# Second layer's projections in units of four tiles with split operands

**Profile.** How to read it: one execution, slowest core, us unless ns; L and a number is a source line. 1 busy time by engine, 2 the same in 40 slices (tenths; PEclk the granted TensorE clock), 3 DMA queues, 4 the chain that set the end, 5 groups by cost and what they waited for, 6 DMA issues and landing times.

```text
span 886.8 us, 21329 instructions
## 1 busy us (share of the span) xinstructions
PE 790.1 (89%) x6524; PEld 702.3 (79%) x6524; DVE 599.0 (68%) x1538; ACT 413.3 (47%) x1104; POOL 419.1 (47%) x514
## 2 busy tenths in 40 slices
PE   6999999999999999996999978777678648999993
PEld 5888749999999999995999976555456536898883
DVE  5878865666666666774777767878697516766761
ACT  5445255444444444442545555556553425534530
POOL 3766761443444444966888811111110152566425
PEclk9999999999999999998999987989888869999997
DMA  8777422333343334525666633444444383576424
GB/s 269 238 246 271 158 71 76 114 119 116 114 128 102 115 120 128 160 85 172 198 193 203 199 116 91 117 122 126 112 124 108 60 274 115 132 184 133 78 24 48
DMA packets 158389, 123.19 MB, mean 139 GB/s; under 512 B 51298, under 2 KB 148578, under 8 KB 158308
## 3 DMA queue, kind: packets, MB, share of 16 engines
q1 hardware_dynamic: 145444, 96.34, 36.1%
q0 software_dynamic: 12288, 25.31, 11.8%
q10 hardware_dynamic: 576, 0.52, 0.2%
HBM read 68.77 MB, written 40.76 MB: 124 GB/s over the span
## 4 chain that ended last, share of the span: by engine, by line
PE 72%; SPq 8%; DVE 6%; issue 5%; DMA 3%; POOL 2%; ACT 1%; DVEq 1%; POOLq 0%; ACTq 0%
PE bank L843 14%; PE banks L861 11%; PE bank L1068 10%; PE bank L901 7%; SPq L594 5%; PE banks L1084 4%; PE banks L717 4%; PE bank L724 3%; PE banks L771 2%; PE banks L782 2%; PE bank L830 2%; PE bank L910 2%; PE banks L910 2%; PE banks L916 1%; SPq L587 1%
## 5 line engine op out<-in xcount | busy, mean ns | idle before, releaser
L843 PE MATMUL bank<-rw,rt 128*128 128x128 f32 x1136 | 138.7, 276 | 0.9 <-ACT rw L1168 0.6
L843 PEld LDWEIGHTS bank<-rw,rt 128*128 128x128 f32 x1136 | 132.5, 192 | 1.8 <-issue 1.3
L861 PE MATMUL banks<-r_split,rt_split 128*128 x852 | 118.8, 289 | 0.1
L861 PEld LDWEIGHTS banks<-r_split,rt_split 128*128 128x128 f32 x852 | 106.1, 190 | 0.3 <-issue 0.3
L1977 POOL TENSOR_TENSOR rw<-r,rw 128x128 f32<-128x128 f32 x64 | 41.8, 654 | 135.5 <-DMA rw<-in_sin_q 135.5
L1068 PE MATMUL bank<-r_split 128*128 128x512 f32 x384 | 91.9, 400 | 6.0 <-issue 3.2
L1068 PEld LDWEIGHTS bank<-r_split 128*128 128x128 f32 x384 | 73.9, 194 | 22.0 <-issue 6.6
L2026 POOL TENSOR_TENSOR rw<-rw 128x256 f32<-128x256 f32 x32 | 24.0, 753 | 140.2 <-ACT rw L1271 138.1
L1588 DVE TENSOR_TENSOR rt_split<-rw,rt_split 128x512 fp32r<-128x512 f32 x71 | 54.7, 771 | 49.4 <-ACT rt_split L1219 49.4
L1965 POOL DMA_INDIRECT rows_by_expert<-rw,slots x64 | 66.3, 1037 | 36.1 <-DVE slots L1479 19.6
L1582 DVE TENSOR_TENSOR rw<-rw 128x512 f32<-128x512 f32 x71 | 54.1, 762 | 41.4 <-ACT rw L1213 41.1
(11 more groups left out here) (248 smaller groups left out, 1690.6 us busy)
## 6 DMA issues: line engine op xcount, KB each, us to landing
rw<-rows_by_expert SPq DMA_DIRECT2D x71, 128.0 KB, 2.1
results_by_slot<-rw SPq DMA_DIRECT2D x71, 128.0 KB, 2.1
r<-in_w SPq DMA_DIRECT2D x16, 512.0 KB, 4.7
rw<-r SPq DMA_DIRECT2D x32, 256.0 KB, 2.7
rt<-in_w SPq DMA_DIRECT2D x8, 1024.0 KB, 6.1
rw<-in_x SPq DMA_DIRECT2D x16, 256.0 KB, 3.3
rw<-in_sin_q SPq DMA_DIRECT2D x32, 128.0 KB, 2.6
rw<-x_layer SPq DMA_DIRECT2D x32, 128.0 KB, 2.2
```

The costliest lines, as they stand in the source:

```text
L843: last = pe.matmul(bank[1 + t % 2][:, k * P:(k + 1) * P], c_w1[:, t % 2, c, k * P:(k + 1) * P], c_xT[:, t % 2, c, :], start=c == 0, stop=c ...
L861: last = pe.matmul(bank[6 + t % 2][:, 0:D], h[:, t % XB, c, :], w[:, ds(e2, 1), o + c * D:o + (c + 1) * D], start=n == 0, stop=n == 3 * HC ...
```

**Starting point.**

| | before |
|---|---|
| median of 3 runs (lowest to highest), us | 888.79 (884.32 to 889.42) |
| the profiled execution: its own time, span, us | 888.57, 886.8 |
| matmuls of queries and keys, first and last start, us | 414.6 to 521.2 |
| last scores, in the chain of waits, us | 522.32 to 522.68 |
| 450 to 500 us: PE, DVE, ACT, POOL busy; granted clock | 50.0, 39.2, 26.1, 42.6 us; 1.00 |
| 500 to 550 us: the same | 42.3, 36.5, 25.7, 12.6 us; 0.82 |
| in the stage, one gather on POOL, one add of the output bias | 1044 ns, 746 ns |
| one combine of 256 columns on DVE (first, second) | 492 ns, 496 ns |
| one copy of a transposed tile on ACT (256 columns); of a group of 128 with bias | 383 ns, 374 ns |

**Reference program.**

```python
x = x + attn0(layernorm(x)) + ffn0(layernorm(x))      # ffn0: top 2 of 8 experts, weights w_f
xn = layernorm(x)
q, k, v = xn @ Wq + bq, xn @ Wk + bk, xn @ Wv + bv    # layer 1: blocks of 64, 8 heads
scores = (xn @ Wg.T).T                                # 8 experts choose 512 tokens each
x = x + (softmax(q @ k.T / sqrt(32)) @ v) @ Wo + bo + ffn1(xn, scores)
```

**Modification.** The stage goes by units: two of two tiles, six of four, two of two. The activations and the weights are each split into a high part (rounded to the format that TensorE takes in one pass) and a low part (the rest), and each product is three matmuls: high by high, high by low, low by high. Queries and keys run 512 columns at a time; values and scores are one matmul of 264 columns. The weights are split during the first layer's experts, once the buffers they share are free. ScalarE normalises. POOL does nothing but gathers, up to eight tiles ahead. The sum x is stored without the output bias, which POOL adds in block attention.

```diff
+        wqkv0_s, wq1_hi = sb_twice("wqkv0", [P, DC, KVR + D])
+        wqkv1_s, wq1_lo = sb_twice("wqkv1", [P, DC, 3 * D + E])
...
+        UNITS = [(0, 2), (2, 2)] + [(t, 4) for t in range(4, NT - 4, 4)] + [(NT - 4, 2), (NT - 2, 2)]
+        NU = len(UNITS)
+        DB = 8
...
+            def transpose_unit(u):
+                t0, n, b, _ = unit(u)
+                pe.wait_ge(xn_r, NT + t0 + n)
+                pe.wait_ge(xlo_d, DC * u)
+                for c in range(DC):
+                    for i in range(n):
+                        last = pe.transpose(bank[c][:, i * P:(i + 1) * P], d_xn[:, t0 % DB + i, c * P:(c + 1) * P],
+                                            ident[:, :])
+                    last.then_inc(aT_ps, 1)
+            def queries_keys(u):
+                t0, n, _, _ = unit(u)
+                if u == 0:
+                    pe.wait_ge(wq1_r, 2)
+                pe.wait_ge(xlo_d, DC * (u + 1))
+                for j in range(2 * DC):
+                    if 4 * u + j >= 2:
+                        pe.wait_ge(qk1_sb, 4 * u + j - 1)
+                    k = 0
+                    for c in range(DC):
+                        for w, x in ((wq1_hi, d_hi), (wq1_hi, d_lo), (wq1_lo, d_hi)):
+                            last = pe.matmul(bank[2 + j % 2][:, 0:n * P], w[:, c, j * P:(j + 1) * P],
+                                             x[:, u % 2, c, 0:n * P], start=k == 0, stop=k == 3 * DC - 1)
+                            k += 1
                     last.then_inc(qk1_ps, 1)
-                if in_range(s, NT):
-                    transpose_x(sd, s, d_xn)
-                if s.at_least(1) and in_range(s.back(1), NT):
-                    if b.at_least(2):
-                        pe.wait_ge(v1_sb, b.t - 1)
+            def values_scores(u):
+                t0, n, _, _ = unit(u)
+                if u == 0:
+                    pe.wait_ge(ao_sb, NT)
+                else:
+                    pe.wait_ge(sc_kept, u - (1 if u > 1 and UNITS[u][1] + UNITS[u - 1][1] == 4 and t0 % 4 else 0))
+                for i in range(n):
+                    k = 0
                     for c in range(DC):
-                        last = pe.matmul(bank[3 + b.par][:, 0:D], xT[:, c, :], wqkv1_s[:, c, 2 * D:3 * D],
-                                         start=c == 0, stop=c == DC - 1)
-                    last.then_inc(v1_ps, 1)
-                    if b.at_least(1):
-                        pe.wait_ge(sc_sb, b.t)
-                    for c in range(DC):
-                        last = pe.matmul(bank[5][:, 0:E], xT[:, c, :], wg1_s[:, c, :], start=c == 0, stop=c == DC - 1)
-                    last.then_inc(sc_ps, 1)
-            for t in range(4):
-                step_d(Step(t // 2, t % 2))
-            with pe.Fori(2, NT // 2) as m:
-                for par in range(2):
-                    step_d(Step(m, par))
-            step_d(Step(NT // 2, 0))
+                        for x, w in ((d_hi, wq1_hi), (d_hi, wq1_lo), (d_lo, wq1_hi)):
+                            last = pe.matmul(bank[4 + (t0 + i) % 4][:, 0:D + E], x[:, u % 2, c, i * P:(i + 1) * P],
+                                             w[:, c, 2 * D:3 * D + E], start=k == 0, stop=k == 3 * DC - 1)
+                            k += 1
+                last.then_inc(v1_ps, 1)
+            transpose_unit(0)
+            for u in range(NU):
+                queries_keys(u)
+                if u + 1 < NU:
+                    transpose_unit(u + 1)
+                values_scores(u)
...
+                if t == 10:
+                    act.wait_ge(consts_b, 16 * 6)
+                    act.activation(wq1_hi[:, :, :], wqkv1_s[:, :, :], ACT.Copy).then_inc(wq1_r, 1)
+            def keep_queries_keys(u):
+                t0, n, _, _ = unit(u)
+                for j in range(2 * DC):
+                    act.wait_ge(qk1_ps, 4 * u + j + 1)
+                    act.activation(qk_all[:, j, t0 * P:(t0 + n) * P], bank[2 + j % 2][:, 0:n * P], ACT.Identity,
+                                   bias=bqk1_s[:, j:j + 1]).then_inc(qk1_sb, 1)
+            def high_xT(u):
+                t0, n, _, _ = unit(u)
+                if u >= 2:
+                    act.wait_ge(v1_ps, u - 1)
+                for c in range(DC):
+                    act.wait_ge(aT_ps, NT + DC * u + c + 1)
+                    act.activation(d_hi[:, u % 2, c, 0:n * P], bank[c][:, 0:n * P], ACT.Copy).then_inc(aT_sb, 1)
+            def normal_unit(u):
+                t0, n, b, _ = unit(u)
+                act.wait_ge(mom_r, NT + t0 + n)
+                if u >= 2:
+                    act.wait_ge(rs_r, NT + u - 1)
+                act.activation(d_sd[:, u % 2, 0:n], d_mv[:, u % 2, 0:n, 1], ACT.Sqrt, bias=eps_c[:, :]).then_inc(std_r, 1)
+                act.wait_ge(nm_r, NPR + u + 1)
+                for v in range(units_done(t0 + n - 1 - DB)):
+                    act.wait_ge(sd.xn_out[v % 2], 16 * (v // 2 + 1))
+                    act.wait_ge(aT_ps, NT + DC * (v + 1))
+                for i in range(n):
+                    act.activation(d_xn[:, t0 % DB + i, :], d_x[:, t0 % DB + i, :], ACT.Identity,
+                                   bias=d_nm[:, u % 2, i:i + 1], scale=d_rs[:, u % 2, i:i + 1]).then_inc(xn_r, 1)
+            for u in range(NU + 2):
+                if u >= 2:
+                    keep_queries_keys(u - 2)
+                if 1 <= u < NU + 1:
+                    high_xT(u - 1)
+                if u < NU:
+                    normal_unit(u)
...
+                if t == 12:
+                    dve.wait_ge(wq1_r, 1)
+                    dve.tensor_tensor(wq1_lo[:, :, :], wqkv1_s[:, :, :], wq1_hi[:, :, :].bitcast(F32), ALU.subtract)\
+                       .then_inc(wq1_r, 1)
...
+            def combine(u, t):
+                dve.wait_ge(xg_in[u % 4], 16 * (len(range(u % 4, ST0, XB)) + u // 4 + 1))
+                dve.wait_ge(dy_in[t % 4], 32 * (t // 4 + 1))
+                x_t = d_x[:, t % DB, :]
+                d_y = d_y4[t // 4 % 2][:, t % 4, :, :]
+                mark(dve.scalar_tensor_tensor(x_t, d_y[:, 0, :], top_w[:, 0, t:t + 1], x_t, ALU.mult, ALU.add))
                 marked()
-                dve.scalar_tensor_tensor(d_x[:, i, :], d_y[:, i, 1, :], top_w[:, 1, t:t + 1], d_x[:, i, :],
-                                         ALU.mult, ALU.add).then_inc(x1_r, 1)
-            def step_d(s):
-                if in_range(s, NT):
-                    combine(s.t)
-                    dve.wait_ge(x1_r, s.t + 1)
-                    mark(dve.bn_stats(d_st[:, s.par, :], d_x[:, s.t % XB, :]))
-                    if not s.at_least(2):
-                        marked()
-                        moments(sd, s, d_st, d_mv)
-                if s.at_least(2) and in_range(s.back(2), NT):
-                    b = s.back(2)
-                    dve.wait_ge(v1_ps, b.t + 1)
-                    if in_range(s, NT):
-                        marked()
-                    dve.tensor_tensor(r2[:, ds(b.t * D, D)], bank[3 + b.par][:, 0:D], bv1_s[:, :], ALU.add)\
-                       .then_inc(v1_sb, 1)
-                    if in_range(s, NT):
-                        moments(sd, s, d_st, d_mv)
-                    dve.wait_ge(sc_sb, b.t + 1)
-                    dve.tensor_copy(sc_all[:, :, ds(b.t, 1)], d_sc[:, b.par, :].unsqueeze(2)).then_inc(sc_kept, 1)
-                if in_range(s, NT):
-                    normalise(sd, s, d_x[:, s.t % XB, :], d_mv, d_sd, d_rs, d_xn)
-            for t in range(NT + 2):
-                step_d(Step(t // 2, t % 2))
-            dve.wait_ge(sc_kept, NT)
+                dve.scalar_tensor_tensor(x_t, d_y[:, 1, :], top_w[:, 1, t:t + 1], x_t, ALU.mult, ALU.add).then_inc(x1_r, 1)
+                dve.wait_ge(x1_r, t + 1)
+                mark(dve.bn_stats(d_st[:, u % 2, t - UNITS[u][0], :], x_t))
+            def moments_unit(u):
+                t0, n, _, _ = unit(u)
+                marked()
+                if u >= 2:
+                    dve.wait_ge(nm_r, NPR + u - 1)
+                    dve.wait_ge(std_r, NT + u - 1)
+                for i in range(n):
+                    dve.bn_aggr(d_mv[:, u % 2, i, :], d_st[:, u % 2, i, :]).then_inc(mom_r, 1)
+            def low_xT(u):
+                t0, n, _, _ = unit(u)
+                for c in range(DC):
+                    dve.wait_ge(aT_sb, NT + DC * u + c + 1)
+                    if c == 0 and u >= 2:
+                        dve.wait_ge(v1_ps, u - 1)
+                    dve.tensor_tensor(d_lo[:, u % 2, c, 0:n * P], bank[c][:, 0:n * P],
+                                      d_hi[:, u % 2, c, 0:n * P].bitcast(F32), ALU.subtract).then_inc(xlo_d, 1)
+            def scale_unit(u):
+                t0, n, _, _ = unit(u)
+                dve.wait_ge(std_r, NT + u + 1)
+                if u >= 2:
+                    dve.wait_ge(xn_r, NT + UNITS[u - 2][0] + UNITS[u - 2][1])
+                dve.reciprocal(d_rs[:, u % 2, 0:n], d_sd[:, u % 2, 0:n]).then_inc(rs_r, 1)
+                dve.wait_ge(rs_r, NT + u + 1)
```

(203 more changed lines are left out.)

**Forecast.** The projections were taken to be bound by a loop through ScalarE's order and TensorE's two banks: five periods of 12.6 us (63 us) plus small units and drain, from 415.1 to 523.4 us, as before. Forecast 889 us, range 878 to 899.

**Effect.** Run time went up by 2.2%.

| | before | after |
|---|---|---|
| median, us (lowest to highest) | 887.74 (884.32 to 889.42, 10 runs) | 906.56 (904.3 to 911.61, 10 runs) |
| span of the profiled execution, us | 886.8 | 908.0 |
| last start of the experts' matmuls (second product, layer one), us | 399.8 | 400.4 |
| first comparison of the search, where block attention begins, us | 523.9 | 536.1 |
| first expert matmul of the second layer, us | 726.2 | 747.1 |

The kernel is slower: ratio 1.0221, 95% interval 1.0199 to 1.0244. The spans differ by 21.2 us. Subtracting the marks one from the next: 0.6 us up to the last matmuls of the first layer's experts, 11.6 more up to the first comparison, 8.7 in block attention (202.3 us before, 211.0 after), and 0.3 behind it. So there are two losses, in two stages.

A forecast was written before the change was run, and what follows sets the result against it.

The forecast's parts named there:

- the matmuls behind the wait: Projection loop, queries and keys: the last two groups, after TensorE stalls for its two banks, were put at 2.7 us.
- the bias add: Block attention: POOL's add of the output bias was said to hide in POOL's idle time, with no cost given.
- The loop: Projections: from VectorE's low parts of one unit to the next, through ScalarE's order and TensorE's two banks, 12.6 us.
- TensorE's lighter work: Projections: TensorE's own work per four tiles was to fall from 13.2 us to 10 us.
- VectorE's 10.7 us a unit: Projections, if ScalarE's order were no stall: stage some 16 us earlier, kernel 873 us; faster by over 1% had chance 0.18.
- the other terms: Loop: low parts 1.55, combining 3.1, moments, root and scale 1.6, kept group 0.6, transposes 0.7, kept group and high part 0.8.
- The four normalisations: Projection loop: ScalarE's normalising of one unit of four tiles, put at 1.6 us.
- A clock somewhat below full adds little: Projections: a TensorE clock somewhat below full was said to add little; no size was given.
- Start and small units: Projections: units of two tiles at 8.7 and 10.2 us at the start, 11.1 and 8.8 at the end, drain 6.5.
- The first low part: Start of the projections: VectorE's first low part at 415.1 us, from which the stage was to end at 523.4.
- The weights' split: First layer's experts: splitting the weights was said to hide there; no size was given.
- The slower rival of the forecast: Projections: idling TensorE's clock halves, its 3.4 us in the loop double, some 20 us more, 909 us; slower by over 1%: 0.17.

**Why the prediction was wrong.**

The forecast was 889 us within 878 to 899; the kernel took 906.56 us, against 887.74 before.

The main cause of the slowdown is the order written for ScalarE in the projections. It keeps a unit's queries and keys only after it has normalised the next unit, while TensorE has two banks for four groups and so waits after the second group. The twelve matmuls behind that wait then run at half clock. With the first two groups kept ahead of the normalisation, and nothing else moved, the kernel took 883.35 us instead of 906.56, and that stage ended 13.5 us earlier than before instead of 12.2 later. The second cause is the output bias added by POOL in block attention: without that add alone the kernel took 899.52 us. With both edits it took 875.75. The time lies above the range because the forecast put two terms too low: the matmuls behind the wait, and the bias add, which it put at nothing.

- **The loop was seen, and right.** The forecast said that TensorE's lighter work (about 10 us per four tiles, from 13.2) would not show, as the loop through ScalarE's order was longer. In the trace TensorE stands idle 24.1 us of the stage for ScalarE's copies, and keeping the first two groups ahead of the normalisation brings the period to 10.3 us. The forecast also said that without this stall the stage would go at VectorE's 10.7 us a unit. The size is near; but in the chain of waits with that order the unit is TensorE's 6.8 us and then ScalarE's root and normalisation, not VectorE.
- **The loop was undersized: 12.6 us forecast, 13.7 measured.** Two terms failed, together by 2.3 us, and the other terms came in 1.2 us lower than forecast and hid half of that. The twelve matmuls behind the wait were put at 2.7 us, and take 4.5 us: TensorE idles 2.6 us before them, and its granted clock is 0.50 (1.2 GHz) for the next 3 us. With ten extra matmuls in the wait, whose results nobody reads, they took 3.07 us, the period fell to 12.25 us and the kernel to 899.15 us. The Trainium skill says, in "TensorE: Matmul & The Clock Gate", What's actually happening, that a gate sets the array's clock by how busy it has been, to 1.2 GHz after idling and 2.4 GHz after work; this trace agrees, with 0.50 behind the wait and 1.00 in the stretch of full work after it. The four normalisations were put at 1.6 us, which is about four copies of 256 columns at 383 ns, and take 2.07, four that start 0.5 us apart and last 589 ns each. The same form, with a scale and a bias per row, stood in the first stage of the kernel before at 590 ns:

```profile
L1133 ACT ACTIVATE rw<-rw,rt 128x256 f32<-128x256 f32 x30 | 16.2, 590 | 1.1 <-DVE rt L1412 1.1
```

- **"A clock somewhat below full adds little" was the step that failed most in kind.** The forecast gave the clock no term in the loop. The clock is not low by a little everywhere: in one unit it was 0.97 in the wait (472.50 to 474.70 us), 0.50 in the 3 us behind it and 1.00 from 479.30 us, and the slow matmuls are exactly those that the loop waits for.
- **Start and small units.** The first low part was forecast at 415.1 us and came at 417.5; the two periods up to the first unit of four tiles at 8.7 and 10.2 us, and took 9.9 and 11.7, at a granted clock of 0.66 from 420 to 430 us and 0.68 from 430 to 440. Five periods of four tiles took 68.7 us (439.1 to 507.8) against 63, and the end of the stage behind them 27.5 against 26.4. Together the stage ended some 12 us later than the kernel before's, where it had been forecast to end with it.
- **That the bias add hides in POOL's idle time was wrong.** POOL has the time: it is busy for 7 of 36 us at the start of block attention. But VectorE is held while POOL adds. The key update of the threshold search, 228 ns on average before, averaged 360 ns, with single ones at 802 ns. Operations of VectorE behind the search were stretched too, and at the end of the stage POOL's bias adds stood in the chain themselves. Block attention took 211.0 us for 202.3. Without the add the longest key update was 281 ns and the stage 201.8 us. The Trainium skill, "SBUF — State Buffer", Who interferes with whom, says that a VectorE instruction with two inputs in SBUF contends with a GpSimd instruction that reads SBUF. The key update has two, and the trace agrees in the main: its eleven long ones, 0.37 to 0.80 us, each end within 0.05 us of the end of a bias add, while two others that overlapped POOL's adds took 0.23 us as alone.
- **The weights' split was rightly called hidden:** the first layer's experts end 0.6 us later.
- **The slower rival of the forecast** was a clock that halves for TensorE's part of the loop, 909 us. It had the mechanism, and only part of the size was reached (the twelve matmuls grew by 1.8 us, not by all of the 2.7 put for them), but it was given as the unlikely case. That 909 lies so near 906.56 is in part luck: it put the stage's loss at some 20 us where 12.2 were measured, and it had no cost for the bias add, which is 7.0 us.

**What to carry to other kernels.**

When an engine's work is made cheaper, follow one unit around the loop of all engines, in the order that each engine's program has, and ask which copy frees the bank that the next group needs: here that order cost 23 us of 907 and hid the 13.5 us by which the lighter stage ends earlier than before once the order is changed (509.6 against 523.1 us). Price the matmuls behind a recurring wait at the lower clock, not at the mean of the stage, and take a term from a row of the same form (a 590 ns row stood in the trace). An add moved to an engine with idle time is free only if no other engine's short operations on the critical chain meet it.

**What the runs showed of the hardware that was not expected.**

- TensorE waits 2.6 us in every 13.7 us of the changed stage. Behind the wait that ends at 474.7 us the granted clock was 0.50 for 3 us, and the twelve matmuls there took 4.5 to 4.6 us in five of the six units of four tiles. In the sixth TensorE had waited 1.45 us, the clock behind it was 1.00, and they took 3.07 us. With ten matmuls in the wait the granted clock between 430 and 490 us was 0.97, and without them 0.84.
- A VectorE operation of eight columns, 227 ns alone, took up to 802 ns in the changed kernel, where POOL has two adds of 256 columns in a row per tile. One that started 0.09 us before the end of the first add (587.09, the adds being 586.45 to 587.85 us) lasted to the end of the second; two others that overlapped the first add and the start of the second (570.32 and 616.72 us) took 0.23 us as alone. What decides between the two is open.
- Wasted work can pay: the ten extra matmuls per unit made the kernel 7.4 us faster (899.15 against 906.56).
